# Splitting the expert weights in small pieces on ScalarE and VectorE instead of in whole operations on GpSimd

## The chip, the cores and the metric

The kernel runs on one core of a Trainium2 chip. The metric is the device time of one execution in microseconds. Matmuls run on TensorE, and VectorE, ScalarE and GpSimd do the elementwise work; SyncE issues the transfers.

## What is computed

The kernel is a cross-attention block followed by a dense mixture of experts, for 16 batches of 256 tokens of 256 features. Only the second part is touched by the change. It is this, in the reference (4096 tokens, 8 experts, 1024 hidden units):

```python
logits = jnp.einsum('bld,ed->ble', x, gate_weight)
kth_val = jnp.sort(logits.reshape(-1))[expert_k - 1]
mask = (logits >= kth_val).astype(x.dtype)
gates = logits * mask
h = jax.nn.gelu(jnp.einsum('bld,ehd->bleh', x, w1) + b1, approximate=True)
y = jnp.einsum('bleh,edh->blde', h, w2) + b2.T[None, None]
out = jnp.einsum('blde,ble->bld', y, gates)
```

All experts are computed for all tokens.

## The kernel before

**Precision.** Every float32 operand of a matmul is split in two float32r tensors: the rounded part (`hi`) and the rest (`lo` = raw - `hi`). A product is three matmuls, hi by hi, hi by lo and lo by hi.

**Tiling of the experts.** The expert loop is outermost: expert 0 (`first`), then a hardware loop over three pairs of experts (1 to 6), then expert 7. Within an expert the 4096 tokens go in 8 tiles of 512, taken in pairs; within a tile the 1024 hidden units go in 8 groups of 128. So a pair of tiles has 16 slots, `k` = 0 to 15, and an expert has 64 steps. In a step TensorE makes the next hidden tile (`hidden`, L981, 6 matmuls of 512 columns into one of two PSUM banks), then adds the present one into the output (`output`, L994, 12 matmuls of 256 columns). ScalarE applies the gelu (L817, PSUM to `h_raw`), VectorE splits it (`h_hi` at L883, `h_lo` at L885), and TensorE's `output` waits for that. At slots 7 and 15, when a tile of tokens is complete, VectorE also adds four output tiles, weighted by their gates, to `x1` (L893). `hidden` needs the gelu of the bank's earlier use, and an engine's order is the order of the program.

**Expert 0** does more. In its first two pairs of tiles VectorE and TensorE search the k-th largest logit, and the outputs are kept without gates in the buffers `stage` that otherwise hold raw weights. In its third pair they are added (`add_ungated`). In its last pair (tiles 6 and 7) each slot has two more matmuls for `b2` (L1041) and an addition to `x1` (`add_b2`, L959).

**The weights.** SyncE loads one expert's raw `w1` and `w2` (each 128 x 2048 floats) into the two `stage` buffers. There is one raw copy, and two sets of `hi` and `lo`, used by the experts in turn. Expert 0's weights are split on ScalarE and VectorE ahead of the first step (L809 to L859). The others are split on GpSimd in four whole operations (`split`, L796 to L801) as soon as the raw weights are there and the expert that used the same set is done: expert 1's at the beginning of the last pair of expert 0, expert e's in the first steps of expert e - 1. `w_ready` then lets TensorE go over to the next expert and SyncE load the next raw weights. Expert 7's are the last, so nothing is split while expert 7 runs.

Of the kernel before, what the change touches and what calls it, by code (L numbers as in the profile page):

```python
# [11 lines left out]
F32 = mybir.dt.float32  # L12
# [10 lines left out]
KC = D // P  # L23
# [654 lines left out]
def experts(nc, ctx, io, keep):  # L678
# [8 lines left out]
    def sem(name):  # L687
        return ctx.enter_context(nc.semaphore(name))

    sp_passed, dve_passed, pool_passed = sem("experts_sp_passed"), sem("experts_dve_passed"), sem("experts_pool_passed")  # L690

    w1_raw, w2_raw = (stage[:].rearrange("p (c n) -> p c n", c=c) for stage, c in zip(stages, (KC, JC)))
    w1_hi, w1_lo = ([sb(f"w1_{n}{s}", [P, KC, H], F32R) for s in range(2)] for n in ("hi", "lo"))
# [30 lines left out]
    y_bank = [psum[:, 4 + 2 * s:6 + 2 * s, :].rearrange("p a (c d) -> p (a c) d", d=D) for s in range(2)]  # L724

    b_loaded, b2_stacked, out_stored = sem("bias_loaded"), sem("b2_stacked"), sem("out_stored")
    w1_hi_done, w2_hi_done, w_ready, first_w1_hi, first_w2_hi, first_w1, first_w2 = (sem(n) for n in (
        "w1_hi_done", "w2_hi_done", "w_ready", "first_w1_hi", "first_w2_hi", "first_w1", "first_w2"))
    h_full, gelu_done, h_hi_done, h_split, h_used, y_free = (sem(n) for n in ("h_full", "gelu_done", "h_hi_done", "h_split", "h_used", "y_free"))
    gT_full, gT_ready, b2_split, b2_full, b2_added = (sem(n) for n in ("gT_full", "gT_ready", "b2_split", "b2_full", "b2_added"))  # L730
    b1_set, ones_set, rows_set = sem("b1_set"), sem("ones_set"), sem("rows_set")
# [1 line left out]
        "counted", "summed", "sign_done", "step_done", "gates_done", "gates_ready", "ungated_done"))  # L733

    N_T = TT * JC

    FREE_H, FREE_RAW, FREE_USED, FREE_Y, FREE_W, FREE_BIT = HB, 2, HN, 2, 1, STEPS
    SLOTS = 2 * JC
# [16 lines left out]
    with nc.Block() as block:  # L755
# [29 lines left out]
        @block.gpsimd  # L785
        def _(pool):
            pool.sem_inc(w_ready, FREE_W)
            pool.memset(ones[:], 1.0).then_inc(ones_set, 1)
            pool.memset(b2_rows[:].bitcast(F32), 0.0).then_inc(rows_set, 1)
            pool.memset(gates_split[:].bitcast(F32), 0.0).then_inc(rows_set, 1)  # L790

            def split(e, s):
                pool.wait_ge(raw_loaded, 32 * e + 32)
                pool.wait_ge(h_used, N_T * (e - 1) + FREE_USED)
                alone(pool, pool_passed)
                pool.tensor_copy(w1_hi[s][:], w1_raw).then_inc(w1_hi_done, 1)  # L796
                pool.wait_ge(w1_hi_done, e)
                pool.tensor_tensor(w1_lo[s][:], w1_raw, w1_hi[s][:].bitcast(F32), ALU.subtract)
                pool.tensor_copy(w2_hi[s][:], w2_raw).then_inc(w2_hi_done, 1)
                pool.wait_ge(w2_hi_done, e)  # L800
                pool.tensor_tensor(w2_lo[s][:], w2_raw, w2_hi[s][:].bitcast(F32), ALU.subtract).then_inc(w_ready, 1)  # L801

            over_experts(pool, lambda: None, split)

        @block.scalar
        def _(act):
            act.sem_inc(gelu_done, FREE_H)
            act.wait_ge(raw_loaded, 32)
            act.activation(w1_hi[0][:], w1_raw, ACT.Copy).then_inc(first_w1_hi, 1)  # L809
            act.activation(w2_hi[0][:], w2_raw, ACT.Copy).then_inc(first_w2_hi, 1)  # L810
            act.wait_ge(b_loaded, 16 * 2)

            def gelu(e, s, t, j):
                n = N_T * e + JC * t + j
                act.wait_ge(h_full, n + 1)
                act.wait_ge(h_split, n + 1)
                act.activation(h_raw[j % 2][:], h_bank[j % HB], ACT.Gelu_apprx_tanh,  # L817
                               bias=b1_now[s][:, j:j + 1]).then_inc(gelu_done, 1)

            def set_bias(e, s):  # L820
                act.activation(b1_now[s][:], b1[:, col(JC * e, JC)], ACT.Copy).then_inc(b1_set, 1)
                act.wait_ge(b1_set, e + 1)

            def first():
                def tiles(t):
                    for k in range(SLOTS):
                        gelu(0, 0, t + k // JC, k % JC)

                set_bias(0, 0)
                with act.Fori(0, SEARCH) as i:  # L830
                    tiles(2 * i)
                for k in range(SLOTS):
                    gelu(0, 0, 2 * SEARCH + k // JC, k % JC)
                    if k >= SLOTS - TILES // 4:
                        g = k - (SLOTS - TILES // 4)
                        act.wait_ge(gT_full, g + 1)
                        act.activation(gT[:, g, :], psum[:, 2, 0:P], ACT.Copy).then_inc(gT_ready, 1)
                tiles(2 * SEARCH + 2)

            def expert(e, s):  # L840
                def tiles(t, last):
                    for k in range(SLOTS):
                        gelu(e, s, t + k // JC, k % JC)

                set_bias(e, s)
                over_tiles(act, tiles)

            over_experts(act, first, expert)

        @block.vector  # L850
        def _(dve):
# [27 lines left out]
            def split(e, t, j):  # L879
                n = N_T * e + JC * t + j  # L880
                dve.wait_ge(gelu_done, n + 1 + FREE_H)
                dve.wait_ge(h_used, n + 1)
                dve.tensor_copy(h_hi[j % HN][:], h_raw[j % 2][:]).then_inc(h_hi_done, 1)  # L883
                dve.wait_ge(h_hi_done, n + 1)
                dve.tensor_tensor(h_lo[j % HN][:], h_raw[j % 2][:], h_hi[j % HN][:].bitcast(F32), ALU.subtract).then_inc(h_split, 1)  # L885

            def tile_done(e, t):
                dve.wait_ge(h_used, N_T * e + JC * t + JC + FREE_USED)
# [25 lines left out]

            def first():
                split(0, 0, 0)

                with dve.Fori(0, SEARCH) as i:
                    def count_bit(k):
                        n = SLOTS * i + k  # L920
                        dve.wait_ge(step_done, STEPS * n + FREE_BIT)
                        dve.tensor_scalar(flags[:], signed[:], tried[:].bitcast(F32), 0.0, ALU.is_ge, ALU.add, accum_out=count[:]).then_inc(counted, 1)

                    def take_bit(k):
                        n = SLOTS * i + k
                        dve.wait_ge(summed, n + 2)
                        dve.tensor_scalar(accept[:], total, rank[:, 0:1], None, ALU.is_ge).then_inc(step_done, 1)
                        dve.wait_ge(step_done, STEPS * n + 1 + FREE_BIT)
                        alone(dve, dve_passed)
                        dve.copy_predicated(found[:], accept[:], tried[:]).then_inc(step_done, 1)  # L930
                        dve.tensor_scalar(bit[:], bit[:], 1, None, ALU.logical_shift_right).then_inc(step_done, 1)  # L931
                        dve.wait_ge(step_done, STEPS * n + 3 + FREE_BIT)
                        dve.tensor_tensor(tried[:], found[:], bit[:], ALU.bitwise_or).then_inc(step_done, 1)  # L933

                    def keep_ungated(e, t, y):
                        tile_done(e, t)
                        dve.tensor_copy(ungated[y][:, bass.ds(CT * D * i, CT * D)], y_bank[y].rearrange("p c d -> p (c d)")).then_inc(y_free, 1)  # L937

                    pair(0, 2 * i, False, keep_ungated, count_bit, take_bit)

                dve.wait_ge(step_done, STEPS * SLOTS * SEARCH + FREE_BIT)
                dve.tensor_tensor(kth[:], found[:].bitcast(F32), sign[:], ALU.mult).then_inc(sign_done, 1)
                dve.wait_ge(sign_done, 4)
                dve.scalar_tensor_tensor(gates[:], logits[:], kth[:, 0:1], logits[:], ALU.is_ge, ALU.mult).then_inc(gates_done, 1)
                dve.wait_ge(gates_done, 1)
                dve.wait_ge(rows_set, 2)
                dve.tensor_copy(gates_split[:, :, 0:E], gates[:])
                dve.tensor_copy(gates_split[:, :, 2 * E:3 * E], gates[:]).then_inc(gates_done, 1)
                dve.wait_ge(gates_done, 2)
                dve.tensor_tensor(gates_split[:, :, E:2 * E], gates[:], gates_split[:, :, 0:E].bitcast(F32), ALU.subtract).then_inc(gates_ready, 1)  # L950

                def add_ungated(k):
                    t, c = k // CT, k % CT
                    gated_add(0, t, c, ungated[t % 2][:, (t // 2 * CT + c) * D:(t // 2 * CT + c + 1) * D]).then_inc(ungated_done, 1)

                def add_b2(k):
                    dve.wait_ge(b2_full, k + 1)
                    tiles = x1[:, TILES - 2 - 2 * k:TILES - 2 * k, :]
                    dve.tensor_tensor(tiles, tiles, b2_bank, ALU.add).then_inc(b2_added, 1)  # L959

                pair(0, 2 * SEARCH, False, add, after=add_ungated)
                pair(0, 2 * SEARCH + 2, True, add, after=add_b2)

            def expert(e, s):
                over_tiles(dve, lambda t, last: pair(e, t, last, add))

            over_experts(dve, first, expert)

# [154 lines left out]
```

## Time and profile before

| what | value |
|---|---|
| median of 3 runs | 2087.76 us (2086.0 to 2088.87) |
| span of the profiled execution | 2087.1 us |
| mean granted clock of TensorE | 0.965 of full speed |
| TensorE, VectorE, ScalarE, GpSimd busy | 91%, 60%, 33%, 16% of the span |
| the expert part | from about 565 us to the end |
| gelu starts of the experts 0 to 7 | 572.96, 773.79, 961.21, 1148.28, 1335.81, 1524.39, 1711.90, 1901.79 us |

The median is of runs without a profile; durations are read from one profiled execution, whose span is 0.66 us shorter. Busy times are sums over stages with different limits, and the matmuls are pipelined, so that their durations overlap: a step's time is read from start to start. In a timeline row the bracket says how long the engine had stood idle before the instruction and what released it; "issue" means that nothing the profile shows released it.

### The profile page before, as it was taken

The page shows a single profiled execution, that of the slowest core. Times are in us where ns is not written, and L with a number is a line of the kernel's source. Part 1 is how long each engine was busy: PE and PEld are TensorE (multiplying, and loading weights), DVE is VectorE, ACT ScalarE, POOL GpSimd, SP SyncE. Part 2 cuts the span into 40 slices and gives each one's busy share as a digit, 9 for nine tenths or more (in the row PEclk, how much of TensorE's full clock was granted, in tenths as well). Part 3 has the DMA queues.
Part 4 walks back from the last instruction along what each step waited for, and adds up shares of the span by engine and source line. Part 5 has one row for each costly group of instructions (what it writes and reads, how often), then busy time and mean ns, then how long its engine had stood idle before and what let it go on. Part 6 is the DMA issues. An engine that isn't in the chain of part 4 may idle for free.

```text
span 2087.1 us, 37565 instructions
## 1 busy us (share of the span) xinstructions
PE 1891.4 (91%) x12842; PEld 1671.0 (80%) x12842; DVE 1246.6 (60%) x2494; ACT 688.8 (33%) x1317; POOL 335.7 (16%) x541
## 2 busy tenths in 40 slices
PE   3878888887399989999999899899999999999998
PEld 3766666666288978998999799799989988999998
DVE  3998899898277575445444544544454454444444
ACT  2666666765322212222222222222222222222222
POOL 4343544443300031002000200200020011000000
PEclk9999999999599999999999999999999999999999
DMA  4656556563100111001000100000010000000000
GB/s 91 85 89 92 75 89 92 78 89 51 51 3 0 41 41 41 0 0 41 1 0 1 42 0 0 29 12 0 0 42 0 0 1 1 0 0 11 21 20 31
DMA packets 80590, 65.90 MB, mean 32 GB/s; under 512 B 38664, under 2 KB 75632, under 8 KB 78448
## 3 DMA queue, kind: packets, MB, share of 16 engines
q1 hardware_dynamic: 80496, 64.66, 16.9%
q8 instruction: 58, 0.95, 0.2%
q14 instruction: 36, 0.29, 0.1%
HBM read 30.98 MB, written 8.39 MB: 19 GB/s over the span
## 4 chain that ended last, share of the span: by engine, by line
PE 67%; DVE 3%; issue 1%; ACT 0%; DVEq 0%; ACTq 0%
PE psum L994 34%; PE psum L981 33%; DVE h_hi L883 1%; DVE h_lo L885 1%; ACT h_raw L817 0%; DVE stage L937 0%; PE psum L1021 0%; PE psum L1041 0%; DVE x L893 0%; DVE w_lo L857 0%; ACT w_hi L809 0%; DVE x L959 0%; PE psum L1031 0%; DVE bit L931 0%; DVE tried L933 0%
## 5 line engine op out<-in xcount | busy, mean ns | idle before, releaser
L817 ACT ACTIVATE h_raw<-psum,b 128x512 f32<-128x512 f32 x512 | 351.8, 687 | 1145.1 <-PE psum L981 1145.1
L883 DVE CAST h_hi<-h_raw 128x512 fp32r<-128x512 f32 x512 | 245.7, 480 | 694.7 <-ACT h_raw L817 690.8
L994 PE MATMUL psum<-w_hi,h_hi 128*128 128x256 f32 x2048 | 581.9, 284 | 38.6 <-DVE h_lo L885 36.4
L994 PE MATMUL psum<-w_hi,h_lo 128*128 128x256 f32 x2048 | 579.3, 283 | 0.0
L994 PE MATMUL psum<-w_lo,h_hi 128*128 128x256 f32 x2048 | 579.0, 283 | 0.0
L994 PEld LDWEIGHTS psum<-w_hi,h_hi 128*128 128x128 f32 x2048 | 389.0, 190 | 68.2 <-DVE h_lo L885 42.5
L981 PE MATMUL psum<-x2T_hi,w_hi 128*128 (+1 forms) x1024 | 411.8, 402 | 9.1 <-DVE w_lo L857 4.9
L994 PEld LDWEIGHTS psum<-w_lo,h_hi 128*128 128x128 f32 x2048 | 395.4, 193 | 18.7
L981 PE MATMUL psum<-x2T_lo,w_hi 128*128 (+1 forms) x1024 | 407.1, 398 | 0.0
L885 DVE TENSOR_TENSOR h_lo<-h_raw,h_hi 128x512 fp32r<-128x512 f32 x512 | 393.0, 768 | 17.7
L981 PE MATMUL psum<-x2T_hi,w_lo 128*128 (+1 forms) x1024 | 400.8, 391 | 0.0
L994 PEld LDWEIGHTS psum<-w_hi,h_lo 128*128 128x128 f32 x2048 | 389.2, 190 | 0.0
L350 ACT ACTIVATE probs<-psum,neg_max 128x256 f32<-128x256 f32 x512 | 214.3, 482 | 109.8 <-DVE neg_max L442 95.7
L981 PEld LDWEIGHTS psum<-x2T_hi,w_lo 128*128 128x128 f32 x1024 | 194.2, 190 | 44.8
L981 PEld LDWEIGHTS psum<-x2T_hi,w_hi 128*128 128x128 f32 x1024 | 194.6, 190 | 34.5 <-DVE w_lo L857 5.3
L981 PEld LDWEIGHTS psum<-x2T_lo,w_hi 128*128 128x128 f32 x1024 | 196.3, 192 | 21.5
L448 DVE TENSOR_SCALAR stage<-psum 128x512 f32<-128x512 f32 x256 | 175.0, 684 | 35.6 <-PE psum L595 35.5
L595 PE MATMUL psum<-ident,probs 128*128 128x128 f32 x1024 | 171.1, 293 | 27.1 <-ACT probs L350 25.3
L796 POOL CAST w_hi<-stage 128x2048 fp32r<-128x2048 f32 x7 | 14.9, 2126 | 1063.1 <-PE psum L994 901.7
L442 DVE TENSOR_REDUCE neg_max<-psum 128x2 f32<-128x512 f32 x256 | 173.9, 680 | 4.2 <-PE psum L587 4.1
L595 PEld LDWEIGHTS psum<-ident,probs 128*128 128x128 f32 x1024 | 120.7, 148 | 64.3 <-ACT probs L350 40.7
L587 PE MATMUL psum<-k_stk,q_stk 128*128 128x256 f32 x512 | 132.2, 342 | 23.3 <-ACT probs L350 19.5
(142 smaller groups left out, 1461.7 us busy)
## 6 DMA issues: line engine op xcount, KB each, us to landing
q_stk<-q_hi SPq DMA_DIRECT2D x64, 128.0 KB, 4.2
k_stk<-k_hi SPq DMA_DIRECT2D x64, 128.0 KB, 4.9
stage<-in_w1T SPq DMA_DIRECT2D x8, 1024.0 KB, 4.8
stage<-in_w2T SPq DMA_DIRECT2D x8, 1024.0 KB, 6.8
x<-in_x SPq DMA_DIRECT2D x16, 256.0 KB, 2.7
ctx_raw<-in_ctxT SPq DMA_DIRECT2D x16, 256.0 KB, 3.5
k_stk<-k_lo SPq DMA_DIRECT2D x32, 128.0 KB, 5.0
q_stk<-q_lo SPq DMA_DIRECT2D x32, 128.0 KB, 5.5
```

The source lines that it names most:

```text
L350: last = act.activation(probs[j % PROBS][:, c, :], scores[SCORE_BANK[k]][:, c, :], ACT.Exp, bias=neg_max[:, k, c:c + 1])
L442: dve.tensor_reduce(neg_max[:, k, :], scores[SCORE_BANK[k]], AX_X, ALU.max, negate=True).then_inc(max_done, 1)
L448: dve.tensor_scalar(probsT[j], turned[j % 2], 0.0, None, ALU.max).then_inc(probsT_ready, 1)
L587: last = pe.matmul(scores[SCORE_BANK[k]][:, c, :], q_stk[h][:, j, c * P:(c + 1) * P], k_stk[h][:, j, :], start=True, stop=True)
L595: last = pe.transpose(turned[j % 2][:, c, i * P:(i + 1) * P], probs[j % PROBS][:, i, c * P:(c + 1) * P], ident[:])
L796: pool.tensor_copy(w1_hi[s][:], w1_raw).then_inc(w1_hi_done, 1)
L817: act.activation(h_raw[j % 2][:], h_bank[j % HB], ACT.Gelu_apprx_tanh, bias=b1_now[s][:, j:j + 1]).then_inc(gelu_done, 1)
L883: dve.tensor_copy(h_hi[j % HN][:], h_raw[j % 2][:]).then_inc(h_hi_done, 1)
L885: dve.tensor_tensor(h_lo[j % HN][:], h_raw[j % 2][:], h_hi[j % HN][:].bitcast(F32), ALU.subtract).then_inc(h_split, 1)
L981: last = pe.matmul(h_bank[j % HB], a, m, start=(i == 0), stop=(i == len(terms) - 1))
L994: last = pe.matmul(y_bank[y][:, c, :], a[j % HN][:, tok], m[s][:, j, :], start=(j == 0 and i == 0 and c % 2 == 0), stop=(j == JC - 1 and i ...
```

## The change

GpSimd's `split` is removed. The same arithmetic is done in pieces of 512 columns. For each piece ScalarE writes the rounded part (`w_high`, a Copy activation) and VectorE the rest (`w_low`, a subtraction), four pieces for `w1` and four for `w2`. They are put behind a slot's usual work: for expert 1 at the slots 6 to 13 of the last pair of expert 0, one piece in each; for the experts 2 to 7 at the slots 10 (a piece of `w1`) and 12 (a piece of `w2`) of each of the four pairs of the expert ahead. `w_ready` now comes from VectorE's last piece, and the counter `w_hi_done` orders the two engines.

```diff
+    CHUNK = KC * H // 4
+    SPLIT_W1, SPLIT_W2, SPLIT_FIRST = 10, 12, 6
...
+    def w_chunk(e, t, k):
+
+        if isinstance(e, int) and e == E - 1:
+            return None
+        return {SPLIT_W1: (0, KC * t * (H // 8)), SPLIT_W2: (1, KC * t * (H // 8))}.get(k)
+
+    def first_chunk(k):
+
+        c = k - SPLIT_FIRST
+        return (c // 4, CHUNK * (c % 4)) if 0 <= c < 8 else None
...
-            def split(e, s):
-                pool.wait_ge(raw_loaded, 32 * e + 32)
-                pool.wait_ge(h_used, N_T * (e - 1) + FREE_USED)
...
-            over_experts(pool, lambda: None, split)
...
+            def w_high(e, s, chunk):
+
+                if chunk is None:
+                    return
+                which, at = chunk
+                raw, hi, _ = w_parts[which]
+                act.wait_ge(raw_loaded, 32 * e + 64)
+                act.wait_ge(h_used, N_T * e + FREE_USED)
+                alone(act, act_passed)
+                act.activation(hi[1 - s][:, col(at, CHUNK)], raw[:, col(at, CHUNK)], ACT.Copy).then_inc(w_hi_done, 1)
...
-                tiles(2 * SEARCH + 2)
+                tiles(2 * SEARCH + 2, lambda k: w_high(0, 0, first_chunk(k)))
...
                         gelu(e, s, t + k // JC, k % JC)
+                        w_high(e, s, w_chunk(e, t, k))
...
+            def w_low(e, s, chunk, n, last):
+
+                if chunk is None:
+                    return
+                which, at = chunk
+                raw, hi, lo = w_parts[which]
+                dve.wait_ge(w_hi_done, 8 * e + n)
+                done = dve.tensor_tensor(lo[1 - s][:, col(at, CHUNK)], raw[:, col(at, CHUNK)], hi[1 - s][:, col(at, CHUNK)].bitcast(F32), ALU.subtract)
+                if last:
+                    done.then_inc(w_ready, 1)
...
+                def add_b2_and_split(k):
+                    add_b2(k)
+                    w_low(0, 0, first_chunk(k), k - SPLIT_FIRST + 1, k - SPLIT_FIRST + 1 == 8)
+
+                pair(0, 2 * SEARCH + 2, True, add, after=add_b2_and_split)
 
             def expert(e, s):
-                over_tiles(dve, lambda t, last: pair(e, t, last, add))
+                over_tiles(dve, lambda t, last: pair(e, t, last, add, after=lambda k: w_low(
+                    e, s, w_chunk(e, t, k), t + (1 if k == SPLIT_W1 else 2), last and k == SPLIT_W2)))
```

## Rows read from the trace of the kernel before

**Rows 1.** The page, busy time of each engine over the whole span.
```profile
PE 1891.4 (91%) x12842; PEld 1671.0 (80%) x12842; DVE 1246.6 (60%) x2494; ACT 688.8 (33%) x1317; POOL 335.7 (16%) x541
```
**Rows 2.** Timeline of ScalarE: start, duration, instruction, idle time before it; one gelu a step.
```profile
732.09 0.69 ACT L817 ACTIVATE h_raw<-psum,b 128x512 f32<-128x512 f32 x1 [2.30 <-PE psum L981]
...
749.63 0.69 ACT L817 ACTIVATE h_raw<-psum,b 128x512 f32<-128x512 f32 x1 [2.35 <-PE psum L981]
...
773.79 0.69 ACT L817 ACTIVATE h_raw<-psum,b 128x512 f32<-128x512 f32 x1 [2.25 <-PE psum L981]
...
1901.79 0.69 ACT L817 ACTIVATE h_raw<-psum,b 128x512 f32<-128x512 f32 x1 [2.01 <-PE psum L981]
...
2078.18 0.69 ACT L817 ACTIVATE h_raw<-psum,b 128x512 f32<-128x512 f32 x1 [2.11 <-PE psum L981]
```
**Rows 3.** Waits from 700 us on: who for whom, us in total, times, longest.
```profile
PE psum L994 <- DVE h_lo L885: 35.0, 14, 5.1
...
PE psum L981 <- issue: 4.2, 2, 2.2
...
PE psum L994 <- issue: 2.2, 2, 1.3
```
**Rows 4.** Timeline around the split of expert 3's weights, all engines.
```profile
965.01 4.62 POOL L798 TENSOR_TENSOR w_lo<-stage,w_hi 128x2048 fp32r<-128x2048 f32 x1
...
965.27 4.90 DVE L885 TENSOR_TENSOR h_lo<-h_raw,h_hi 128x512 fp32r<-128x512 f32 x1
...
970.23 0.58 PE L994 MATMUL psum<-w_hi,h_hi 128*128 128x256 f32 x1 [3.46 <-DVE h_lo L885]
```
**Rows 5.** Timeline of a step with GpSimd still, VectorE and TensorE.
```profile
1146.20 0.43 DVE L883 CAST h_hi<-h_raw 128x512 fp32r<-128x512 f32 x1 [1.64 <-ACT h_raw L817]
...
1146.66 0.69 DVE L885 TENSOR_TENSOR h_lo<-h_raw,h_hi 128x512 fp32r<-128x512 f32 x1
...
1148.08 0.28 PE L994 MATMUL psum<-w_hi,h_hi 128*128 128x256 f32 x1
```
**Rows 6.** Windows around two splits: length, busy us by engine, PEclk, DMA share, GB/s.
```profile
1149.00:1172.00 23.00, 15.69 (x97) 13.17 (x96) 15.98 (x16) 3.44 (x5) 13.66 (x4) 1.00 0.24 93
...
1525.00:1548.00 23.00, 18.03 (x98) 15.34 (x97) 13.61 (x16) 3.51 (x6) 13.66 (x4) 0.85 0.25 93
```
**Rows 7.** Timeline of TensorE around the split at 1525, instructions after idle time.
```profile
1528.01 0.49 PE L981 MATMUL psum<-x2T_hi,w_hi 128*128 x1 [2.25 <-issue]
...
1530.75 0.58 PE L994 MATMUL psum<-w_hi,h_hi 128*128 128x256 f32 x1 [0.90 <-issue]
...
1540.82 0.39 PE L994 MATMUL psum<-w_hi,h_hi 128*128 128x256 f32 x1 [1.83 <-DVE h_lo L885]
```
**Rows 8.** Lines L817 and L821 of ScalarE: count, ns min/median/max, first and last start.
```profile
L817 ACT ACT_TABLE_LOAD  x2: 1283/1283/1283, 569.8 to 618.8; - x2
...
L821 ACT ACTIVATE b<-b x8: 193/198/201, 569.3 to 1899.6; 128x8 f32 x6, 128x8 f32<-128x8 f32 x2
```
**Rows 9.** Timeline of expert 0's own split, ScalarE and VectorE.
```profile
567.52 1.89 ACT L810 ACTIVATE w_hi<-stage 128x2048 fp32r<-128x2048 f32 x1
567.65 2.29 DVE L857 TENSOR_TENSOR w_lo<-stage,w_hi 128x2048 fp32r<-128x2048 f32 x1 [2.32 <-ACT w_hi L809]
...
569.86 2.29 DVE L859 TENSOR_TENSOR w_lo<-stage,w_hi 128x2048 fp32r<-128x2048 f32 x1
```
**Rows 10.** Timeline of expert 0's last pair, slots 7 and 8, VectorE and TensorE.
```profile
754.04 0.70 DVE L885 TENSOR_TENSOR h_lo<-h_raw,h_hi 128x512 fp32r<-128x512 f32 x1
...
755.51 0.28 PE L994 MATMUL psum<-w_hi,h_hi 128*128 128x256 f32 x1
...
756.43 0.43 DVE L883 CAST h_hi<-h_raw 128x512 fp32r<-128x512 f32 x1 [1.10 <-ACT h_raw L817]
```
**Rows 11.** Timelines of SyncE and GpSimd: the load of expert 1's weights and its first user.
```profile
721.62 0.39 SPq L769 DMA_DIRECT2D stage<-in_w1T  x1
...
729.16 1.90 POOL L796 CAST w_hi<-stage 128x2048 fp32r<-128x2048 f32 x1 [161.49 <-DMA stage<-in_w2T]
```

More of the change, by code:

```diff
@@ L688, in sem @@
         return ctx.enter_context(nc.semaphore(name))
-    sp_passed, dve_passed, pool_passed = sem("experts_sp_passed"), sem("experts_dve_passed"), sem("experts_pool_passed")
+    sp_passed, dve_passed, act_passed = sem("experts_sp_passed"), sem("experts_dve_passed"), sem("experts_act_passed")
     w1_raw, w2_raw = (stage[:].rearrange("p (c n) -> p c n", c=c) for stage, c in zip(stages, (KC, JC)))
@@ L726, in experts @@
     b_loaded, b2_stacked, out_stored = sem("bias_loaded"), sem("b2_stacked"), sem("out_stored")
-    w1_hi_done, w2_hi_done, w_ready, first_w1_hi, first_w2_hi, first_w1, first_w2 = (sem(n) for n in (
-        "w1_hi_done", "w2_hi_done", "w_ready", "first_w1_hi", "first_w2_hi", "first_w1", "first_w2"))
+    w_hi_done, w_ready, first_w1_hi, first_w2_hi, first_w1, first_w2 = (sem(n) for n in (
+        "w_hi_done", "w_ready", "first_w1_hi", "first_w2_hi", "first_w1", "first_w2"))
     h_full, gelu_done, h_hi_done, h_split, h_used, y_free = (sem(n) for n in ("h_full", "gelu_done", "h_hi_done", "h_split", "h_used", "y_free"))
@@ L735, in experts @@
     N_T = TT * JC
+    CHUNK = KC * H // 4
+    SPLIT_W1, SPLIT_W2, SPLIT_FIRST = 10, 12, 6
+    w_parts = [(stages[i][:], [b[:].rearrange("p c n -> p (c n)") for b in hi], [b[:].rearrange("p c n -> p (c n)") for b in lo])
+               for i, (hi, lo) in enumerate(((w1_hi, w1_lo), (w2_hi, w2_lo)))]
+    def w_chunk(e, t, k):
[5 more added lines that the diff above has]
+        return (c // 4, CHUNK * (c % 4)) if 0 <= c < 8 else None
     FREE_H, FREE_RAW, FREE_USED, FREE_Y, FREE_W, FREE_BIT = HB, 2, HN, 2, 1, STEPS
@@ L790, in _ @@
             pool.memset(gates_split[:].bitcast(F32), 0.0).then_inc(rows_set, 1)
-            def split(e, s):
-                pool.wait_ge(raw_loaded, 32 * e + 32)
-                pool.wait_ge(h_used, N_T * (e - 1) + FREE_USED)
[L795 to L801, printed above, removed]
-            over_experts(pool, lambda: None, split)
         @block.scalar
@@ L822, in set_bias, with tiles @@
                 act.wait_ge(b1_set, e + 1)
+            def w_high(e, s, chunk):
[7 more added lines that the diff above has]
+                act.activation(hi[1 - s][:, col(at, CHUNK)], raw[:, col(at, CHUNK)], ACT.Copy).then_inc(w_hi_done, 1)
             def first():
-                def tiles(t):
+                def tiles(t, after=lambda k: None):
                     for k in range(SLOTS):
                         gelu(0, 0, t + k // JC, k % JC)
+                        after(k)
                 set_bias(0, 0)
@@ L961, in first @@
                 pair(0, 2 * SEARCH, False, add, after=add_ungated)
-                pair(0, 2 * SEARCH + 2, True, add, after=add_b2)
+                def add_b2_and_split(k):
+                    add_b2(k)
+                    w_low(0, 0, first_chunk(k), k - SPLIT_FIRST + 1, k - SPLIT_FIRST + 1 == 8)
+                pair(0, 2 * SEARCH + 2, True, add, after=add_b2_and_split)
             def expert(e, s):
-                over_tiles(dve, lambda t, last: pair(e, t, last, add))
+                over_tiles(dve, lambda t, last: pair(e, t, last, add, after=lambda k: w_low(
+                    e, s, w_chunk(e, t, k), t + (1 if k == SPLIT_W1 else 2), last and k == SPLIT_W2)))
             over_experts(dve, first, expert)
```

## The prediction

> **What bounds the kernel now.** I read the page first, then the list of waits, then the order of time around the weight splits. TensorE is busy 91% of the span and GpSimd 16% [rows 1], so TensorE is the engine to follow and the question is where it stands still. The expert part is a chain of equal steps, and each step has one gelu, so the starts of the gelus time the steps. Expert 7, in which no weights are split any more, takes 63 steps from 1901.79 to 2078.18 us: 176.39 / 63 = 2.80 us each [rows 2]. That is TensorE's own work, 6 wide and 12 narrow matmuls, at the full granted clock. Experts 1 to 6 take 1901.79 - 773.79 = 1128.00 us [rows 2]; 6 x 64 x 2.80 = 1075.14 us would do. So 52.86 us are lost there. The last pair of tiles of expert 0 loses time in the same way: its eight steps from 749.63 to 773.79 take 24.16 us, 3.02 us each, while the three steps from 732.09 to 749.63 take 17.54 us, which is 8.48 us too long [rows 2]. The first step of expert 1 still carries a part of `b2` (3.02 - 2.80 = 0.2 us), which is no loss. In all 52.86 - 0.2 + 8.48 = 61.1 us are lost.
>
> Where they go: in this part TensorE waited 35.0 us for VectorE's `h_lo`, in 14 waits, and 4.2 + 2.2 us in four waits that nothing releases ("issue") [rows 3]. One split shows the first kind: GpSimd subtracts a whole weight part for 4.62 us, VectorE's `h_lo`, begun 0.26 us later, takes 4.90 us and ends 0.54 us after GpSimd, and TensorE then starts after 3.46 us of idle time [rows 4]. The same instruction takes 0.69 us when GpSimd is still [rows 5]. VectorE is held by GpSimd's instruction, and TensorE by VectorE. There are seven splits with 28 GpSimd instructions, and 14 waits, about two for each split. The rest, 61.1 - 35.0 - 6.4 = 19.7 us, is clock: around a split the granted clock is at its lower level, 1.2 instead of 2.4 GHz, for a while. In the 23 us around the split at 1525 the mean is 0.85, that is 0.30 x 23 = 6.9 us at the lower level, which cost 3.45 us; around the one at 1149 it is 1.00 [rows 6].
>
> **The change part by part.** *Removed:* GpSimd's 28 instructions, and with them all that holds VectorE. The gain is the 61.1 us less what doesn't come from GpSimd. First, the 6.4 us of "issue" [rows 3] stay: they stand where the loop over pairs of experts jumps back (1151 and 1528), and TensorE's program isn't changed. Second, at 1528 TensorE has idled 2.25 us by "issue", and the matmul at 1530.75 already takes 0.58 us, before the only wait for `h_lo` of this split (1.83 us, at 1540.82) [rows 7]. So this fall of the clock has the jump ahead of it, and I keep its 3.45 us. Gain: 61.1 - 6.4 - 3.45 = 51.3 us. The clock's part has two ends: if it falls at neither jump the gain is 54.7, if at both 47.8 us. I take one fall, as before has one in two.
>
> *Added on ScalarE:* 56 copies of 128x512 (8 for each of seven experts). One is between the 0.198 us of the 128x8 bias copy [rows 8] and the 1.89 us of 128x2048 [rows 9]; by the line through both, 0.198 + 1.69 x 504 / 2040 = 0.62 us. Behind it in ScalarE's order stands the next gelu. A gelu is preceded by 2.01 to 2.25 us of idle time [rows 2], so 0.62 us fits with 1.4 us to spare: nothing. Without that cover each would cost up to 0.62 us.
>
> *Added on VectorE:* 56 subtractions of 128x512, the same shape as `h_lo`: 0.69 us [rows 5]. Their place is behind the split of the next hidden tile, where VectorE idles 1.64 us [rows 5]; the slots 10 and 12 lie clear of the slots 7 and 15, in which it also adds four output tiles. 0.69 fits with 0.95 us to spare: nothing. That both engines read the same raw weights doesn't slow them: the 2.29 us subtraction ran beside ScalarE's 1.89 us copy for most of its time, and took 2.29 us again without it [rows 9].
>
> A rule speaks against small pieces. The Trainium skill, in "VectorE: DVE Perf Modes", on the TRN2 errata, says that each instruction pays a fixed cost again, and advises large tiles. The trace has that cost: four pieces of 0.69 us are 2.76 us, one of 128x2048 is 2.29 us [rows 5, 9], so 0.47 us for each of 14 weight parts, 6.6 us in all. Were it on the path, the sum would be 2042 instead of 2036 us; by the idle time it isn't.
>
> *Expert 0* is tighter: eight pieces in slots 6 to 13, and every slot also adds `b2` to `x1`. In a plain slot VectorE still idles 1.10 us. In slot 7, where it adds output tiles too, it has no idle time: `h_lo` ends at 754.74 and TensorE's first use is at 755.51, 0.77 us later [rows 10]. The piece moves `h_lo` by up to 0.69 us, which leaves 0.08 us. I take nothing, and 0.2 us at most.
>
> *Waits:* ScalarE now waits for the raw weights, with the gelus queued behind it. For expert 1 the load is issued at 721.62 and its data released GpSimd by 729.16 [rows 11]; the first piece comes behind the gelu of slot 6, about 732.09 + 3.02 = 735.1. That leaves 5.9 us. Later loads are released by the last subtraction (slot 12 of an expert's last pair) and needed at slot 10 of the next expert: 14 steps x 2.80 = 39 us, against some 7.5 us. SyncE has nothing else in its queue then. VectorE's wait for ScalarE's piece has been met a gelu earlier. TensorE's wait for the next expert's weights comes at slot 15, behind the split of slot 14 that VectorE makes after its last piece, so it's met too. Once the stall is gone, TensorE's own 2.80 us is what is late next.
>
> **Sum.** 2087.1 - 51.3 = 2035.8 us of span. The median of the runs stands 0.66 us above the profiled span, so 2036.5, rounded 2036.
>
> **The rivals.** *Pieces not hidden:* if the loops' registers, waits and the piece push `h_lo` past TensorE's use. From `h_lo`'s end (1147.35) to TensorE's use (1148.08) there are 0.73 us [rows 5], behind the 0.95 us of idle time. Fully bare on VectorE it is 56 x 0.69 = 38.6 us: 2075. A part of it: 2042 to 2075. Against it: both margins.
>
> *Slower than before:* a table load for each copy. If Copy weren't in the gelu's table, each of 56 pieces would take two loads of 1.283 us [rows 8]: 0.62 + 2.57 = 3.19 us in 2.1 us of idle time, 1.08 us bare, 60 us in all: 2096. It decides from 51.3 / 56 = 0.92 us bare for each piece on. Against it: the eight bias copies run from 569.3 to 1899.6 and the two loads lie at 569.8 and 618.8, so seven copies between gelus brought none after the start [rows 8].
>
> *No change:* GpSimd isn't what holds VectorE, and the 4.90 us come back with the pieces: 2087. Against it: rows 4 beside rows 5.
>
> *Late weights:* the load for expert 1 lands over 5.9 us later than before; each us beyond costs one. Up to 2045. Nothing in the profile speaks for it.
>
> *More gain:* the jumps cost TensorE nothing either: 2087.1 - 61.1, so 2026. Nothing in the change touches them.
>
> **How the numbers follow.** The forecast, one fall of the clock more or less and the 0.2 us of expert 0 included, is 2032 to 2041 and gets 0.78; pieces not hidden 0.09; late weights 0.03; more gain 0.04; no change 0.03; slower 0.03. The range 2029 to 2047 takes in the forecast, the 6.6 us of the small pieces and parts of three neighbours, about 0.85. Faster by over 0.2% (4 us, about what a measurement of this kernel can tell from no change): 0.78 + 0.09 + 0.03 + 0.04 = 0.94; same 0.03; slower 0.03.
>
> **What the changed profile would show.** GpSimd has no instruction after 568 us. `h_hi` and `h_lo` have means of 0.43 and 0.69 us. TensorE's waits for `h_lo` fall from 35.0 to under 3 us. The two "issue" groups stay near 4.2 and 2.2 us, and the clock is at its lower level at most about 7 us in all after 740. ScalarE shows 56 copies of about 0.62, VectorE 56 subtractions of 0.69 us. Experts without a jump take 179.2 us. I am wrong if the steps with a piece are longer than 2.80 us, if table loads appear, or if the 35 us come back as waits of TensorE for another line.

## The result and the profile after

The changed kernel takes 2034.57 us (2033.44 to 2036.26, 4 runs) against 2086.88 us before; the ratio is 0.9749 with the interval 0.9729 to 0.9768. The forecast was 2036 us. The profiled execution has a span of 2033.0 us.

The line numbers have moved: `hidden` is L1013, `output` L1026, the gelu L819, `h_hi` L898, `h_lo` L900, ScalarE's piece L835 and VectorE's L909. First the page's busy times, which answer to [rows 1]:

```profile
PE 1876.5 (92%) x12842; PEld 1661.2 (82%) x12842; DVE 1215.1 (60%) x2550; ACT 717.0 (35%) x1373; POOL 240.5 (12%) x513
```

GpSimd has 28 instructions less, ScalarE and VectorE 56 more each, and VectorE is busy for 31.5 us less although it does more. Why, the groups of instructions from 568 us on show (count, busy us, mean ns, idle time before):

```profile
L900 DVE TENSOR_TENSOR h_lo<-h_raw,h_hi 128x512 fp32r<-128x512 f32 x512 | 354.4, 692 | 17.6
...
L898 DVE CAST h_hi<-h_raw 128x512 fp32r<-128x512 f32 x512 | 218.8, 427 | 673.6 <-ACT h_raw L819 669.8
...
L909 DVE TENSOR_TENSOR w_lo<-stage,w_hi x36 | 24.6, 684 | 0.0
L835 ACT ACTIVATE w_hi<-stage x36 | 22.5, 626 | 0.0
...
L909 DVE TENSOR_TENSOR w_lo<-stage,w_hi 128x512 fp32r<-128x512 f32 x20 | 13.7, 684 | 0.0
L835 ACT ACTIVATE w_hi<-stage 128x512 fp32r<-128x512 f32 x20 | 12.5, 624 | 0.0
```

No `h_hi` or `h_lo` is held any more: their means are those of the undisturbed ones in [rows 5]. A piece takes 0.63 us on ScalarE and 0.68 us on VectorE. TensorE's waits from 700 us on answer to [rows 3] (us in total, times, longest):

```profile
PE psum L1013 <- issue: 4.9, 2, 2.6
...
PE psum L1026 <- issue: 1.0, 1, 1.0
...
PE psum L1026 <- DVE h_lo L900: 0.6, 1, 0.6
```

35.0 us of waits for `h_lo` are 0.6 us now; the waits at the loop's jump are still there. The gelus, as in [rows 2]:

```profile
739.91 0.69 ACT L819 ACTIVATE h_raw<-psum,b 128x512 f32<-128x512 f32 x1 [1.83 <-PE psum L1013]
...
764.04 0.69 ACT L819 ACTIVATE h_raw<-psum,b 128x512 f32<-128x512 f32 x1 [2.25 <-PE psum L1013]
...
1847.72 0.69 ACT L819 ACTIVATE h_raw<-psum,b 128x512 f32<-128x512 f32 x1 [2.02 <-PE psum L1013]
...
2024.12 0.69 ACT L819 ACTIVATE h_raw<-psum,b 128x512 f32<-128x512 f32 x1 [2.11 <-PE psum L1013]
```

Experts 1 to 6 take 1847.72 - 764.04 = 1083.68 us instead of 1128.00. Expert 0 takes 192.32 us instead of 200.83, its last eight steps (from 739.91) 24.13 instead of 24.16, and expert 7 takes 176.40 as before. So 44.3 + 8.5 = 52.8 us come from the expert part; in the profiled execution the attention part ahead of them happened to be 1.2 us shorter as well.

### The profile page after: what moved, and what is told of

Read it like the earlier page. It is cut to its first block, busy times and chain, and to the rows that moved or that the text cites. A ratio compares the mean times of both kernels' runs of the same rounds, so it can differ in the third digit from the quotient of the medians.

```text
span 2033.0 us, 37847 instructions
## 1 busy us (share of the span) xinstructions
PE 1876.5 (92%) x12842; PEld 1661.2 (82%) x12842; DVE 1215.1 (60%) x2550; ACT 717.0 (35%) x1373; POOL 240.5 (12%) x513
## 4 chain that ended last, share of the span: by engine, by line
PE 70%; DVE 1%; issue 1%; ACT 0%; DVEq 0%; ACTq 0%
PE psum L1026 35%; PE psum L1013 35%; DVE stage L963 0%; PE psum L1053 0%; PE psum L1073 0%; ACT h_raw L819 0%; DVE h_hi L898 0%; DVE w_lo L872 0%; DVE h_lo L900 0%; ACT w_hi L811 0%; DVE x L919 0%; PE psum L1063 0%; DVE bit L957 0%; DVE tried L959 0%; DVE accept L953 0%
## 5 line engine op out<-in xcount | busy, mean ns | idle before, releaser
L819 ACT ACTIVATE h_raw<-psum,b 128x512 f32<-128x512 f32 x512 | 351.8, 687 | 1063.1 <-PE psum L1013 1063.1
L898 DVE CAST h_hi<-h_raw 128x512 fp32r<-128x512 f32 x512 | 218.8, 427 | 673.6 <-ACT h_raw L819 669.8
L1026 PE MATMUL psum<-w_hi,h_hi 128*128 128x256 f32 x2048 | 575.8, 281 | 2.5 <-DVE h_lo L900 1.5
L1026 PE MATMUL psum<-w_hi,h_lo 128*128 128x256 f32 x2048 | 575.1, 281 | 0.0
L1026 PE MATMUL psum<-w_lo,h_hi 128*128 128x256 f32 x2048 | 574.7, 281 | 0.0
L1013 PE MATMUL psum<-x2T_hi,w_hi 128*128 (+1 forms) x1024 | 409.9, 400 | 9.8 <-issue 4.9
L1026 PEld LDWEIGHTS psum<-w_lo,h_hi 128*128 128x128 f32 x2048 | 391.0, 191 | 19.1
L1026 PEld LDWEIGHTS psum<-w_hi,h_hi 128*128 128x128 f32 x2048 | 384.7, 188 | 26.4 <-DVE h_lo L900 2.3
L1013 PE MATMUL psum<-x2T_lo,w_hi 128*128 (+1 forms) x1024 | 405.7, 396 | 0.0
L1013 PE MATMUL psum<-x2T_hi,w_lo 128*128 (+1 forms) x1024 | 399.4, 390 | 0.0
L1026 PEld LDWEIGHTS psum<-w_hi,h_lo 128*128 128x128 f32 x2048 | 384.6, 188 | 0.0
L900 DVE TENSOR_TENSOR h_lo<-h_raw,h_hi 128x512 fp32r<-128x512 f32 x512 | 354.4, 692 | 17.6
L1013 PEld LDWEIGHTS psum<-x2T_hi,w_lo 128*128 128x128 f32 x1024 | 193.3, 189 | 44.4
L1013 PEld LDWEIGHTS psum<-x2T_hi,w_hi 128*128 128x128 f32 x1024 | 193.0, 188 | 35.1 <-issue 5.3
L1013 PEld LDWEIGHTS psum<-x2T_lo,w_hi 128*128 128x128 f32 x1024 | 195.0, 190 | 21.2
L587 PEld LDWEIGHTS psum<-k_stk,q_stk 128*128 128x128 f32 x512 | 83.9, 206 | 27.8 <-ACT probs L350 25.2
```

The costliest lines, as they stand in the source:

```text
L587: last = pe.matmul(scores[SCORE_BANK[k]][:, c, :], q_stk[h][:, j, c * P:(c + 1) * P], k_stk[h][:, j, :], start=True, stop=True)
L1013: last = pe.matmul(h_bank[j % HB], a, m, start=(i == 0), stop=(i == len(terms) - 1))
L1026: last = pe.matmul(y_bank[y][:, c, :], a[j % HN][:, tok], m[s][:, j, :], start=(j == 0 and i == 0 and c % 2 == 0), stop=(j == JC - 1 and i ...
```

## The experiments

All times are medians; the ratio is to the kernel before, measured beside the run on the same chip (its medians there: 2086.32 to 2087.22 us). "Experts 1 to 6" runs from the first gelu of expert 1 to that of expert 7, "expert 0" from its first gelu to that of expert 1, and "issue" is TensorE's longest wait of that kind; all three are from the profiled execution. That one isn't always near the median: e2's is 12.7 us shorter (2028.52 us; its first gelu stands at 559.54 us, those of the other runs at 568 to 575), e4's 5.5 and e12's 4.2 us longer.

| run | us | ratio, interval | expert 0 | experts 1 to 6 | issue |
|---|---|---|---|---|---|
| before | 2086.88 | | 200.83 | 1128.00 | 2.2 |
| after | 2034.57 | 0.9749 (0.9729 to 0.9768) | 192.32 | 1083.68 | 2.6 |
| e1, unread GpSimd work | 2087.59 | 1.0004 (0.9994 to 1.0015) | 192.36 | 1136.28 | 2.7 |
| e2, pieces on GpSimd | 2041.17 | 0.9788 (0.9767 to 0.981) | 193.11 | 1088.63 | 4.4 |
| e3, whole on ScalarE and VectorE | 2040.92 | 0.9783 (0.9762 to 0.9804) | 192.41 | 1087.50 | 4.4 |
| e4, old split in mid-expert | 2094.09 | 1.0035 (1.0022 to 1.0049) | 200.82 | 1140.01 | 2.2 |
| e5, subtraction three times | 2047.53 | 0.9817 (0.9802 to 0.9832) | 199.01 | 1088.14 | 4.3 |
| e6, five times | 2091.31 | 1.0023 (1.0007 to 1.0039) | 211.90 | 1121.28 | 4.5 |
| e7, pairs written out | 2024.88 | 0.9709 (0.9695 to 0.9722) | 192.41 | 1075.37 | none |
| e8, after again | 2034.22 | 0.9755 (0.974 to 0.9769) | 192.34 | 1084.76 | 2.9 |
| e9, slots 4 and 6 | 2032.88 | 0.974 (0.9717 to 0.9763) | 192.41 | 1082.94 | 2.5 |
| e10, slots 10 and 13 | 2038.71 | 0.9774 (0.9751 to 0.9796) | 192.34 | 1089.60 | 4.8 |
| e11, VectorE does both | 2037.88 | 0.9761 (0.9735 to 0.9787) | 192.79 | 1086.81 | 3.5 |
| e12, old kernel written out | 2085.52 | 0.9995 (0.9982 to 1.0009) | 200.58 | 1127.30 | none |

**e1, work on GpSimd that nobody waits for.** The changed kernel, with this for the experts 2 to 7; the spare tile shares its space with two that are no longer used.

```diff
+            with pool.Fori(0, E - 2) as e:
+                pool.wait_ge(h_used, N_T * e + N_T + FREE_USED + 1)
+                for i in range(2):
+                    alone(pool, pool_passed)
+                    pool.tensor_copy(spare[:], some).then_inc(spare_done, 1)
...
+                    pool.tensor_tensor(spare[:], some, other, ALU.subtract).then_inc(spare_done, 1)
```

> The changed kernel, with 24 whole operations on GpSimd added at the places of the old splits of experts 2 to 7; they read x2T and write a spare tile that nothing reads. Theory 1 (GpSimd's instruction holds VectorE's, and that was the loss): the loss of experts 1 to 6 comes back although nobody waits for GpSimd: 52.9 us before less 8.5 us after is 44 us, so about 2079 us, with h_lo's longest near 4.9 us. Theory 2 (the loss was the wait for the weights and for GpSimd's place in the chain): nothing waits for these operations, so 2034 to 2037 us.

The whole gain of the experts 1 to 6 is lost, and 8 us more than that. The timeline shows the picture of [rows 4], though nothing reads `spare`:

```profile
958.75 4.63 POOL L816 TENSOR_TENSOR spare<-x2T_hi,x2T_lo 128x2048 fp32r<-128x2048 f32 x1
...
959.03 4.90 DVE L912 TENSOR_TENSOR h_lo<-h_raw,h_hi 128x512 fp32r<-128x512 f32 x1
...
963.99 0.58 PE L1038 MATMUL psum<-w_hi,h_hi 128*128 128x256 f32 x1 [3.46 <-DVE h_lo L912]
```

So the loss was the hold, not a wait for the weights. The expected 2079 us was too low: here the work starts a step later, behind the jump, so that the wait at the loop's jump and the hold no longer lie together (experts 3 and 5 take 193.3 and 192.8 us, before 187.5 each).

**e4, the same splits elsewhere.** The kernel before with one edit:

```diff
-                pool.wait_ge(h_used, N_T * (e - 1) + FREE_USED)
+                pool.wait_ge(h_used, N_T * (e - 1) + FREE_USED + N_T // 2)
```

> The kernel before with one number changed: the splits of experts 2 to 7 start in the middle of the expert ahead instead of in its first steps. Theory 1: the hold costs as much there, about 8 us each, and at two experts it no longer falls together with the loop's jump, so 2086 to 2095 us. Rival (the boundary between experts is what is crowded): most of the loss goes, 2050 us or less.

7 us slower than before, within what was expected. The place at the boundary isn't what cost.

**e2, small pieces on GpSimd.** `w_high` and `w_low` go; GpSimd does the work of both at the same slots:

```diff
+                pool.wait_ge(h_split, N_T * e + JC * t + k + 2 + FREE_RAW)
+                alone(pool, pool_passed)
+                pool.tensor_copy(hi[1 - s][:, col(at, CHUNK)], raw[:, col(at, CHUNK)]).then_inc(w_hi_done, 1)
+                pool.wait_ge(w_hi_done, 8 * e + n)
+                done = pool.tensor_tensor(lo[1 - s][:, col(at, CHUNK)], raw[:, col(at, CHUNK)], hi[1 - s][:, col(at, CHUNK)].bitcast(F32), ALU.subtract)
```

> The changed kernel's pieces and slots, but both halves of a piece on GpSimd, each started when VectorE has just ended h_lo. Theory 1: a piece holds VectorE for a quarter of the old times, about 0.53 + 1.15 us and some gaps, 1.9 us against 1.64 us of VectorE's idle time and 0.73 us from h_lo to its use, so nearly nothing in experts 1 to 6; in expert 0 the idle time is 1.1 to 1.3 us and some us are lost: 2035 to 2045 us. Rival (any GpSimd work on the weights costs TensorE, whatever its size): more than half of the 51 us is lost again, 2060 us or more.

As theory 1 has it. One piece in the timeline, GpSimd and VectorE:

```profile
1195.63 0.61 POOL L813 CAST w_hi<-stage  x1 [37.22 <-DVE h_lo L912]
1196.49 1.30 POOL L815 TENSOR_TENSOR w_lo<-stage,w_hi  x1 [0.24 <-POOL w_hi L813]
1197.00 1.07 DVE L910 CAST h_hi<-h_raw 128x512 fp32r<-128x512 f32 x1 [1.65 <-ACT h_raw L843]
1198.10 0.69 DVE L912 TENSOR_TENSOR h_lo<-h_raw,h_hi 128x512 fp32r<-128x512 f32 x1
```

GpSimd still holds VectorE: the cast takes 1.07 instead of 0.43 us. But 0.64 us is less than the 0.73 us that `h_lo` has, and experts without a jump take 179.1 us, except 179.7 for expert 1. What is left against the changed kernel lies at the jump (issue 4.4 us) and in expert 0 (0.8 us).

**e3, whole operations on ScalarE and VectorE.**

```diff
-    CHUNK = KC * H // 4
-    SPLIT_W1, SPLIT_W2, SPLIT_FIRST = 10, 12, 6
+    CHUNK = KC * H
+    SPLIT_W1, SPLIT_W2 = 9, 12
...
-        return {SPLIT_W1: (0, KC * t * (H // 8)), SPLIT_W2: (1, KC * t * (H // 8))}.get(k)
+        return {SPLIT_W1: (0, 0), SPLIT_W2: (1, 0)}.get(k)
```

(and only in an expert's last pair)

> The changed kernel's engines, but whole operations of 2048 columns instead of pieces, at slots 9 and 12 of the last pair of each expert. Theory 1 (the engine matters): ScalarE's 1.89 us fits in 2.11 us; VectorE's 2.29 us comes 0.6 us late, less than the 0.73 us to h_lo's use: 2034 to 2038 us. Rival (the size matters): each of 14 whole subtractions stalls TensorE by 1 to 2 us and the clock falls at some: 2050 to 2075 us.

The subtraction takes 2.28 us, and the experts without a jump take 179.1 us: whole operations cost the steps nothing. The 3 us over the expected range are the jump's (issue 4.4 instead of 2.6 us), which neither theory had. Pieces weren't needed on these engines.

**e11, without ScalarE.** `w_high` goes, and in `w_low`:

```diff
+                dve.wait_ge(raw_loaded, 32 * e + 64)
+                dve.tensor_copy(hi[1 - s][:, col(at, CHUNK)], raw[:, col(at, CHUNK)]).then_inc(w_hi_done, 1)
```

> The changed kernel without ScalarE's copies: VectorE rounds each piece itself (0.43 us) and then subtracts (0.69 us). Theory 1: 1.15 us fits in 1.64 us of idle time in the experts, and in expert 0 slot 7 comes 0.4 us late: 2035 us, some us more if the load lands during the jump. Rival (VectorE needs ScalarE's help): 56 x 0.46 us more, 2060 us.

Experts without a jump take 179.2 us: VectorE alone has the room. The load is issued 0.5 us later against the jump, whose wait is 3.5 us.

**e5 and e6, how much room there is.** Further subtractions of the same piece, into a tile that nothing reads:

```diff
+                for i in range(2):
+                    dve.tensor_tensor(extra, raw[:, col(at, CHUNK)], hi[1 - s][:, col(at, CHUNK)].bitcast(F32), ALU.subtract).then_inc(extra_done, 1)
...
                 done = dve.tensor_tensor(lo[1 - s]
```

> The changed kernel with each of VectorE's 56 subtractions made three times (two of them into a tile that nothing reads). Theory 1 (the pieces lie under idle time with 0.95 us to spare, and then 0.73 us to h_lo's use): 2.05 us a piece is 0.4 us late in experts 1 to 6 and costs nothing there; in expert 0, eight slots in a row, some 5 to 7 us: about 2041 us. Rival (the pieces already lie on TensorE's path): 112 x 0.7 us, about 2110 us.

> The same, five times. Theory 1: 3.5 us a piece is 1.1 us more than idle time and margin together, for 48 pieces, 50 us, and 2.2 us for each of the eight in expert 0, 18 us: about 2100 us. Rival (VectorE's idle time is no bound, or far longer): 2035 to 2050 us; rival (already on the path): 224 x 0.7 us, 2190 us.

Three times costs the experts without a jump nothing (179.2 us), and expert 0 6.7 us, as forecast; of the 6.5 us beyond the forecast the jump makes 4.5 (issue 4.3 us), and 2 us aren't explained. Five times costs 5.4 us an expert, not the 8.3 us that 50 us over six experts would be: of the two pieces of a pair only the second lengthens a step. ScalarE's gelus around it, where 4.05 us stand for 2.80:

```profile
1003.85 0.69 ACT L821 ACTIVATE h_raw<-psum,b 128x512 f32<-128x512 f32 x1 [1.59 <-PE psum L1018]
1007.90 0.69 ACT L821 ACTIVATE h_raw<-psum,b 128x512 f32<-128x512 f32 x1 [3.37 <-PE psum L1018]
```

So the margins that hid the piece are real, and they end between three and five pieces. With five, the change would have gained nothing.

**e7 and e12, the jump.** In both kernels, for every engine:

```diff
-        with eng.Fori(0, E // 2 - 1) as pair:
-            for i in range(2):
-                body(2 * pair + 1 + i, (1 + i) % 2)
+        for e in range(1, E - 1):
+            body(e, e % 2)
```

> The changed kernel with the hardware loop over the three pairs of experts written out as six bodies. Theory 1 (the waits called issue, 4.9 + 1.0 us, belong to that loop's jump back): they go, and with them the 8.3 us that experts 3 and 5 take longer than 179.2 us each: about 2026 us. Rival (TensorE's instructions come late at the turn of an expert whatever the loop): the same 2034 us, or more, as six turns then have them.

> The kernel before, with the loop over the three pairs written out. Theory 1 (at experts 3 and 5 the hold and the jump cost at the same place, so the jump's 6.4 us were mostly covered by the hold): experts 1 to 6 still lose about 8 to 9 us each, and the time stays within 3 us of 2087 us. Rival (they add up, as the prediction's sum has it): 6.4 us less, or 10 with the clock, 2077 to 2081 us.

> The changed kernel as it is, beside the run with the pairs written out on the same chip: 2034.6 us, within 0.2%.

The waits of TensorE's matmuls in e7 from 574 us on, all of them:

```profile
PE psum L1025 <- DVE h_lo L899: 1.5, 2, 0.9
PE psum L1052 <- DVE flags L947: 0.5, 1, 0.5
```

No "issue" is left, every expert from 2 to 6 takes 179.2 us, and 2024.88 us beats both kernels; beside e8 on the same chip the intervals don't touch. The same edit does nothing for the kernel before (e12): there the hold covered the jump. Without a jump e12's expert 3 takes 1339.95 - 1151.38 = 188.57 us, no less than the 187.53 us with one:

```profile
1151.38 0.69 ACT L816 ACTIVATE h_raw<-psum,b 128x512 f32<-128x512 f32 x1 [2.01 <-PE psum L980]
...
1339.95 0.69 ACT L816 ACTIVATE h_raw<-psum,b 128x512 f32<-128x512 f32 x1 [2.02 <-PE psum L980]
```

From e12 to e7, with no jump in either (but on two chips), the change is worth 2085.5 - 2024.9 = 60.6 us; by the profiled experts 51.9 + 8.2 = 60.1 us.

**e9 and e10, why the jump's wait differs.** The TensorE program is the same in before, after, e3 and e5, but the wait ranges from 1.9 to 4.4 us. In the runs with 4 us the raw weights are still being loaded at that moment. Two slots moved:

```diff
-    SPLIT_W1, SPLIT_W2, SPLIT_FIRST = 10, 12, 6
+    SPLIT_W1, SPLIT_W2, SPLIT_FIRST = 4, 6, 6
```

(e9; 10, 13 in e10)

> The changed kernel with the pieces at slots 4 and 6 instead of 10 and 12, so that the next load of raw weights is issued some 17 us earlier and has landed before the loop over pairs jumps back. Theory A (a load in flight at the jump lengthens TensorE's wait called issue): each longest issue falls from 2.6 to 2.9 us to about 2.2 us, 1033 of 1034 other things the same, 2033 us. Theory B (the wait depends on the size of the other engines' programs): the same 2.6 to 2.9 us.

> The changed kernel with the second piece at slot 13 instead of 12: the load is issued 2.8 us later. Theory A: TensorE goes on about 2.2 us after the load has landed, so that each jump's issue is about 5.4 us instead of 2.6 to 2.9 and the time about 2040 us. Theory B: the same 2.6 to 2.9 us and 2034 us.

SyncE and TensorE at expert 5, first e9, then e10:

```profile
1461.68 0.33 SPq L784 DMA_DIRECT2D stage<-in_w1T  x1
...
1487.47 0.49 PE L1013 MATMUL psum<-x2T_hi,w_hi 128*128 x1 [1.93 <-issue]
```

```profile
1481.92 0.33 SPq L784 DMA_DIRECT2D stage<-in_w1T  x1
...
1491.01 0.79 PE L1013 MATMUL psum<-x2T_hi,w_hi 128*128 x1 [4.82 <-issue]
```

The windows of just these two waits (length, busy times, PEclk, DMA share, GB/s), e9 and e10:

```profile
1485.54:1487.47 1.93, 0.01 (x1) 0.01 (x1) 1.93 (x5) 0.00 (x0) 0.00 (x0) 1.00 0.04 13
```

```profile
1486.19:1491.01 4.82, 0.01 (x1) 0.01 (x1) 2.15 (x5) 0.00 (x0) 0.00 (x0) 0.73 0.52 214
```

And the transfers of e10 from 1480 to 1492 us by kind (packets, MB, share of 16 engines):

```profile
q1 hardware_dynamic: 288, 2.10, 44.6%
q8 instruction: 2, 0.03, 1.0%
q14 instruction: 2, 0.02, 0.3%
```

Theory A holds in kind: the later the load, the longer the wait. e9 alone would hardly show it, as its other jump still waits 2.47 us, but all the runs together do. In after, e1 and e8 the load is issued 5.7 us ahead of the expert's first gelu, and the waits are 2.3 to 2.9 us; in e11 5.2 us ahead, 3.3 to 3.5; in e2, e3, e5 and e6 4.0 to 4.2 us ahead, 4.1 to 4.5; in e10 2.9 us ahead, 4.6 and 4.8. With no load nearby (before, e4, e9) they are 1.9 to 2.5 us. In the changed kernel the load ends just as the wait begins: `w2` is issued at 1117.37 us and lands 6.9 us later, and TensorE has stopped at 1126.63 - 2.63 = 1124.00.

```profile
1117.37 0.38 SPq L785 DMA_DIRECT2D stage<-in_w2T  x1
...
1126.63 0.54 PE L1013 MATMUL psum<-x2T_hi,w_hi 128*128 x1 [2.63 <-issue]
```

In size theory A was 0.6 to 0.9 us too long (5.4 forecast, 4.55 and 4.82 measured): in e10 TensorE goes on 0.3 us after the load has landed, not 2.2. Instruction transfers (the queues q8 and q14) go with the jump: in the 40 us from 2 us ahead of expert 3's first gelu they are 4 and 3 packets in before, after and e9, 2 and none in e7, 1 and 1 in e12. That TensorE waits for them, and they for the load's packets, is likely, but no run showed it directly. In time e9 and e8 can't be told apart.

## Why the prediction was right

*The hold* is shown by e1, e2 and e4, and its size by e12 and e7: some 60 us, against the 61.1 us of loss in the steps, of which the sum gave 51.3 to the change. The Trainium skill says of this, in "SBUF — State Buffer", section "Who interferes with whom", that VectorE and GpSimd share one pair of ports, and that an instruction of the one that needs them waits until that of the other has ended. The traces agree: 4.90 us beside 4.63 us in e1.

*What stays.* The sum kept 6.4 us of "issue" and 3.45 us of clock at the two jumps, 9.85 us. Measured: experts 1 to 6 take 1083.68 - 1075.14 - 0.2 = 8.3 us more than their steps need. The two "issue" groups gave 5.9 us, 0.5 less than was kept, and the clock's fall was shorter than the one kept: 0.96 in the mean of the 40 us around one jump (3.2 us at the lower level, 1.6 us lost), 1.00 in the 30 us around the other.

```profile
1110.00:1150.00 40.00, 37.37 (x228) 33.08 (x227) 16.72 (x31) 9.23 (x15) 0.00 (x0) 0.96 0.15 55
...
1480.00:1510.00 30.00, 26.75 (x173) 23.95 (x173) 11.99 (x23) 6.97 (x11) 0.00 (x0) 1.00 0.18 73
```

So what stays was taken 1.5 us too large. The mis-sized term is mainly the clock's, 1.6 us instead of 3.45; 0.8 of the 8.3 us isn't accounted for. The fall was kept for the jump at expert 5 and came at the one at expert 3: one of two was left, as forecast, but not the one that was named.

The sum treated the jumps' 9.85 us as a part of the 61.1 us that stands beside the hold. e12 shows that it doesn't: with no jump, the old kernel loses the same. At experts 3 and 5 the hold covered most of the jump's wait, and the change uncovers it; where the two lie apart, in e1 and e4, those experts take 192.8 to 193.6 us. The prediction's reason, that TensorE's program isn't changed, doesn't carry the term, as the wait ranges from 1.9 to 4.8 us with that program (before, e10); that it came out near the 9.85 us is in part luck.

The prediction also called "issue" untouched by the change. That was wrong as a rule: e10 shows that the moved load can lengthen it by 2 us a jump; the slots that were chosen only just avoid that (2.63 and 2.29 us at the experts 3 and 5, against 1.93 and 2.25 us before).

*From the span to the median.* The profiled span is 2.8 us below the 2035.8 us of the sum: 1.5 us from the jumps and 1.2 us from the attention part, which the sum had no term for. The median stands 1.57 us above the span, not 0.66 as taken, so that it is only 1.9 us below 2036.5.

*Hidden pieces.* 0.62 and 0.69 us were forecast, 0.63 and 0.68 us measured, at no cost to a step; e5 and e6 confirm the margin. Expert 0's slot 7 was the tightest place, and there TensorE's load of its stationary operand waits 0.15 us for `h_lo`, without a longer stretch of eight steps (24.13 us, above).

```profile
743.87 0.69 DVE L909 TENSOR_TENSOR w_lo<-stage,w_hi 128x512 fp32r<-128x512 f32 x1
...
744.92 0.69 DVE L900 TENSOR_TENSOR h_lo<-h_raw,h_hi 128x512 fp32r<-128x512 f32 x1
...
745.67 0.19 PEld L1026 LDWEIGHTS psum<-w_hi,h_hi 128*128 128x128 f32 x1 [0.15 <-DVE h_lo L900]
```

*The rivals.* No table load was added, as the line of the gelu shows (the counterpart of [rows 8]), and the weights came in time.

```profile
L819 ACT ACT_TABLE_LOAD  x2: 1283/1283/1283, 568.5 to 617.6; - x2
```

*Small pieces.* Their fixed cost was rightly left out of the sum. The rule that was held against them was read too widely: the Trainium skill, in "VectorE: DVE Perf Modes", on the TRN2 errata, asks for tiles of at least 512 elements, which a piece has. Four pieces take 4 x 0.684 = 2.74 us here and a whole subtraction 2.28 us (e3), and the steps show neither. e2 and e3 say more: on ScalarE and VectorE whole operations cost the steps no more, and on GpSimd small pieces at the right moment nearly as well. What mattered is that nothing makes `h_lo` later than its margin.

## What to carry to other kernels

An engine far off the critical path can still stop one that feeds it: when an instruction's duration grows from 0.69 to 4.90 us, look for a long instruction of another engine that ends just before it. Compare the length of such a hold with the margin up to the next use; below the margin it costs nothing, whichever engine makes it. And at the jump of a long loop, keep transfers out of the way or write the loop out: here a load issued 2.8 us later lengthened the experts 1 to 6 by 5 to 6 us (e10), and writing the loop out gave another 9 us (e7).

## What the hardware did that was not expected

TensorE waits 1.9 to 2.9 us at the jump back of the loop over pairs of experts, and 3.3 to 4.8 us when a load of 2 MB of weights lands 0.7 us or more after the wait has begun (e2, e3, e5, e6, e10, e11); straight through, the same work has no such wait (e7). What TensorE waits for there stays open.
